# Four projections of an attention and FP4 feed-forward block on Trainium2: from three products of high and low halves to plain fp32 matmuls

## The chip, the cores and the metric

The kernel runs on one core of one Trainium2 chip. The metric is the device time of one execution in microseconds (us). TensorE does the matmuls, VectorE, ScalarE and GpSimd the elementwise work, and the transfers are issued by SyncE. In the rows PE is TensorE, DVE VectorE, ACT ScalarE, POOL GpSimd and SP SyncE; L630 is line 630 of the kernel before.

## What is computed

For 32 batches of 512 rows with 256 columns, all in fp32:

```python
mod = (silu(c) @ wmod).reshape(32, 6, 1, 256)        # sa, ca, ga, sb, cb, gb
h = layernorm(x) * (1 + ca) + sa
x = x + ga * (attention(h) @ Wo + bo)                # 16 heads of 16, relative position bias
h = layernorm(x) * (1 + cb) + sb
gate, up = fp4(h) @ fp4(w_gate).T, fp4(h) @ fp4(w_up).T      # 256 -> 704
x = x + gb * (fp4(silu(gate) * up) @ fp4(w_down).T)          # 704 -> 256
```

`fp4` scales blocks of 16 values by their largest magnitude and rounds each to one of 15 FP4 values, and `ga` and `gb` are kept at least 0.25 away from zero. The change touches the four products with Wo, w_gate, w_up and w_down.

## The kernel before, in words

**Order of the work.** Each engine has its program written out by hand, and they meet at semaphores. Work goes in iterations, one per batch, from -2 to 33; iterations 4 to 29 run in a hardware loop of two iterations (`iterations`). An iteration has 16 slots s, and each slot four positions j. At each of the 64 positions TensorE does the scores of one head and one block of 128 keys (L581 to L584, into a ring of two PSUM banks `ps_s`), and for another head of the next batch a matmul whose row maxima are wanted (L597 and L600, `maxima`, into a ring of three banks `ps_m`). ScalarE takes the exponential of the first (L779), VectorE the maximum of the second (L975). Once a slot, ahead of position 1, TensorE weighs the values with the exponentials (L618). All else is a job, with a fixed slot and position in `job_table`. The scores of TensorE's position use a bank that the exponential of two positions before must have left, the maxima one that the L975 of three positions before must have left.

**Jobs.** All jobs share two PSUM banks `ps_x` in turn. A job first waits for the last reader of the job two before it (`reader`), then for its own operands. Four slots are a group, and in a group each of these runs once, for the tiles of 128 rows of different stages: ctxT at position (0, 0), xqT (0, 1), wo (0, 3), g0 (1, 0), oT (1, 2), g1 (1, 3), hT0 (2, 0), hT1 (2, 1), g2 (2, 2) and down (3, 1). ctxT, xqT, hT0 and hT1 transpose the left operands, L680, L687, L695 and L698 to L699. wo is the output projection (256 columns), g0, g1 and g2 are chunks of gate and up side by side (512, 512 and 384 columns), down is the down projection (256 columns, six row tiles of the weights, the last with 64 rows). So there are 128 of each. Other jobs come once a batch: the transposes xT0 and xT1 of the normalised input (L649, slots 5 and 6), the query and key projections p0 to p3 (L656), the value projection v0 and v1 (L663) and the transposes of the maxima m0 and m1.

**The high and low halves.** For each left operand ScalarE copies the transposed tile from PSUM to an fp32r tile, the high half (L826, L830, L844, L847, L848). VectorE then subtracts it from the tile in PSUM, which gives the low half, also fp32r: `low_of` (L1044) at positions (0, 1) and (0, 2) for the output projection and for gate and up, and `low_of_hidden` (L1053, three instructions) at (2, 1) and (2, 2) for down. The weights are split in the same way once, in the set-up (L927, L928, L935 and L941 on VectorE, L745 and L750 on ScalarE). `product` then adds three matmuls per row tile, high by high, high by low and low by high (L630):

```python
terms = [(a, b, dt) for dt in range(tiles) for a, b in ((0, 0), (0, 1), (1, 0))]
for i, (a, b, dt) in enumerate(terms):
    m = mm(out, left[a][0:kn, dt, :], right[b][0:kn, dt, columns], start=i == 0, stop=i == len(terms) - 1)
```

The query, key and value projections are plain fp32 matmuls (`mm` on fp32 tiles) of two row tiles each.

**Around slots 4 and 5.** VectorE normalises the input x_in of a coming batch there: four bn_aggr (L990) at (4, 0), then, when GpSimd has made rstd (L1233), two L995 after the L975 of slot 4, position 2, and two after that of position 3. At position (5, 0) it takes the output projection with ga (L1065, L1068), at (5, 1) the u and h steps of g0 (L1106, L1112). GpSimd's queue in slot 4 is L1231, L1233, L1236, then x_mid plus a row (L1243) and three steps on the hidden tile (L1248, L1250, L1252). L649 of xT0 at (5, 1) waits for x_in and for L1065, the reader of wo's bank; L674 of oT at (5, 2) for L1112.

**Set-up.** Weights are loaded, quantised by VectorE and GpSimd, transposed by TensorE in 14 steps through three banks of PSUM (L554, L563) and copied by ScalarE; each bank has to be left by the high and the low half. VectorE waits on line 944 for three loads of the bias bands before L946.

Of the kernel before, what the change touches and what calls it, by code (L numbers as in the profile page):

```python
# [23 lines left out]
F32 = mybir.dt.float32  # L24
# [8 lines left out]
P = 128  # L33
# [211 lines left out]
def build(nc, x, wq, wk, wv, wo, bq, bk, bv, bo, rel, wg, wu, wd, c_t, wmod, cst, rows_dram, band_dram, parts_dram, out):  # L245
    with ExitStack() as ctx:
# [40 lines left out]
        ctx_h, ctx_l = sb("ctx_h", [P, DT, P], F32R), sb("ctx_l", [P, DT, P], F32R)  # L287
# [3 lines left out]
        xq_h, xq_l = sb("xq_h", [P, DT, P], F32R), sb("xq_l", [P, DT, P], F32R)  # L291
# [4 lines left out]
        hq_h, hq_l = sb("hq_h", [P, FT, P], F32R), sb("hq_l", [P, FT, P], F32R)  # L296
# [90 lines left out]
        w_o_raw = hidden[:].rearrange("p a n -> p (a n)")[:, 0:DT * D].rearrange("p (t n) -> p t n", t=DT)  # L387
# [28 lines left out]
        def _(sp):  # L416
# [11 lines left out]
            for dst, src in ((w_q[:], wq), (w_k[:], wk), (w_v[:], wv), (w_o_raw, wo)):  # L428
                load(dst, src.rearrange("(t p) n -> p t n", p=P))
# [94 lines left out]
        def _(pe):  # L524
# [199 lines left out]
        def _(act):  # L724
# [16 lines left out]
            for op in range(2):  # L741
                for kt in range(DT):
                    for n0, w in ((0, 4 * P), (4 * P, FF - 4 * P)):
                        act.wait_ge(su_pe, SP_["modT"] + job + 1)
                        A(gate_up(w_gu_h, kt, op, n0), from_bank(job, w), ACT.Copy).then_inc(su_act, 1)  # L745
# [18 lines left out]
            def emit(whole):  # L764
                it = whole
                n, par = it.n, it.par
                for s in range(16):
# [3 lines left out]
                    for j in range(4):  # L771
# [20 lines left out]
                        for slot, pos, kind in JOBS:  # L792
# [29 lines left out]
                            elif kind == "ctxT":  # L822
# [3 lines left out]
                                i = A(ctx_h[:].rearrange("p a q -> p (a q)"), ps[:, 0:D], ACT.Copy).then_inc(f1_act.sem, 1)  # L826
                            elif kind == "xqT":
                                ps = read_job(it, s, kind)
                                after(act, f2_dve, it.tile(s, 2), "h2")
                                i = A(xq_h[:].rearrange("p a q -> p (a q)"), ps[:, 0:D], ACT.Copy).then_inc(f2_act.sem, 1)  # L830
# [10 lines left out]
                            elif kind == "hT0":  # L841
                                ps = read_job(it, s, kind)
                                after(act, f3_dve, it.tile(s, 3), "gb")
                                i = A(hq_h[:, 0:4, :].rearrange("p a q -> p (a q)"), ps, ACT.Copy).then_inc(f3_act.sem, 1)  # L844
                            elif kind == "hT1":
                                ps = read_job(it, s, kind)
                                A(hq_h[:, 4, :], ps[:, 0:P], ACT.Copy).then_inc(f3_act.sem, 1)  # L847
                                i = A(hq_h[0:FR, 5, :], ps[0:FR, P:2 * P], ACT.Copy).then_inc(f3_act.sem, 1)  # L848
# [5 lines left out]
        def _(dve):  # L854
# [75 lines left out]
            job = 0  # L930
            for op in range(2):
                for kt in range(DT):
                    for n0, w in ((0, 4 * P), (4 * P, FF - 4 * P)):
                        dve.wait_ge(su_act, SA["w"] + job + 1)
                        step(v.tensor_tensor(gate_up(w_gu_l, kt, op, n0), from_bank(job, w),  # L935
                                             gate_up(w_gu_h, kt, op, n0).bitcast(F32), ALU.subtract))
                        job += 1
            for kt in range(FT):
                kn = P if kt < FT - 1 else FR
                dve.wait_ge(su_act, SA["w"] + job + 1)  # L940
# [377 lines left out]
```

## Time and profile before

| | |
|---|---|
| median of 3 runs | 3792.81 us (3792.51 to 3795.49) |
| span of the profiled execution | 3785.4 us (its total time isn't shown) |
| mean granted TensorE clock | 0.968 of full speed |
| TensorE matmul busy | 3473.1 us, 92% |
| TensorE weight load busy | 2040.4 us, 54% |
| VectorE busy | 3208.1 us, 85% |
| ScalarE busy | 1872.9 us, 49% |
| GpSimd busy | 1696.3 us, 45% |
| moved by DMA | 237.30 MB, 63 GB/s |

The span runs from the first to the last instruction of one execution taken by the profiler. Matmuls overlap in the array, and their ends are modelled, so the duration of one says less than the distance between the starts of two neighbours. "Idle" time in front of an instruction is put down to what released it last.

### The profile page before, as it was taken

To read this page: it belongs to the slowest core of one execution; us is meant where nothing else is said; L and a number is where in the kernel's file an instruction comes from. 1 tells how busy PE (TensorE), PEld (TensorE's weight loads), DVE (VectorE), ACT (ScalarE), POOL (GpSimd) and SP (SyncE) were. 2 spreads that over 40 slices of the span, in tenths; PEclk is the share of its full clock that TensorE was granted. 3 is DMA by queue.
4 is the path that set the end of the run, shared out by engine and by line. 5 is a ranking of instruction groups with operands and counts; after the bars stand their busy time and mean duration, and the time that the engine had idled before them with its cause. 6 is when DMAs were issued, how large, how long until landed. Compare 5 with 4: busy or idle time off the path is not lost.

```text
span 3785.4 us, 81397 instructions
## 1 busy us (share of the span) xinstructions
PE 3473.1 (92%) x22906; PEld 2040.4 (54%) x22906; DVE 3208.1 (85%) x7270; ACT 1872.9 (49%) x3800; POOL 1696.3 (45%) x1773
## 2 busy tenths in 40 slices
PE   1699999999999999999999999999999999999986
PEld 0245555555555555555555555555555555555554
DVE  7468888888888888888888888888888888888976
ACT  2265555545555455555554555555455545555541
POOL 2214544445454444444444445444445444444454
PEclk6799999999999999999999999999999999999997
DMA  3543323233332323332323432323333232333000
GB/s 98 97 83 70 73 50 67 50 65 74 73 62 59 58 54 73 75 73 50 67 46 69 74 72 59 59 56 60 72 73 65 60 55 53 73 75 66 20 22 12
DMA packets 199199, 237.30 MB, mean 63 GB/s; under 512 B 23424, under 2 KB 177568, under 8 KB 198736
## 3 DMA queue, kind: packets, MB, share of 16 engines
q1 hardware_dynamic: 198736, 231.64, 31.3%
q8 instruction: 228, 3.74, 0.4%
q14 instruction: 235, 1.93, 0.2%
HBM read 163.72 MB, written 67.31 MB: 61 GB/s over the span
## 4 chain that ended last, share of the span: by engine, by line
issue 46%; POOL 29%; PE 14%; DVE 6%; POOLq 2%; DMA 2%; SPq 1%; ACT 1%; DVEq 0%; ACTq 0%
POOL hidden L1250 5%; POOL hidden L1248 5%; PE ps_x L630 4%; POOL hidden L1274 4%; POOL parts L1219 3%; POOL proj L1212 3%; PE ps_o L618 2%; PE rings L581 2%; POOL ffn_in L1262 2%; POOL x_mid L1243 2%; POOL rstd L1260 2%; PE rings L597 1%; PE ps_x L656 1%; POOL hidden L1252 1%; POOLq L122 1%
## 5 line engine op out<-in xcount | busy, mean ns | idle before, releaser
L779 ACT ACTIVATE probs<-rings 128x512 f32<-128x512 f32 x2048 | 1208.2, 600 | 997.1 <-PE rings L584 964.5
L975 DVE TENSOR_REDUCE neg_max<-rings 128x1 f32<-128x512 f32 x2048 | 1366.0, 679 | 209.9 <-PE rings L600 205.0
L581 PE MATMUL rings<-q_rows,k_rows 121*128 121x512 bf16 x2048 | 797.6, 390 | 19.1 <-ACT probs L779 9.8
L597 PE MATMUL rings<-k_rows,q_rows 120*128 120x512 bf16 x2048 | 788.1, 385 | 28.4 <-DVE neg_max L975 17.4
L618 PE MATMUL ps_o<-probs,values 128*32 128x512 f32 x4096 | 545.9, 605 | 18.8 <-ACT probs L779 18.8
L581 PEld LDWEIGHTS rings<-q_rows,k_rows 121*128 121x128 bf16 x2048 | 200.3, 98 | 603.3 <-issue 400.2
L600 PE MATMUL rings<-band_m,rev 128*128 128x192 f16 (+1 forms) x2048 | 496.6, 242 | 0.0
L582 PE MATMUL rings<-band_t,rev 128*128 128x128 f16 x2048 | 454.2, 222 | 0.0
L1274 POOL TENSOR_TENSOR hidden<-hidden,inv 128x704 f32<-128x704 f32 x128 | 177.9, 1390 | 598.5 <-DVE inv L1038 598.5
L584 PE MATMUL rings<-band_t,rev 128*128 128x128 f16 (+1 forms) x2048 | 434.1, 212 | 0.0
L840 ACT ACTIVATE tanh<-ps_x 128x256 f32<-128x256 f32 (+1 forms) x384 | 140.4, 365 | 451.1 <-PE ps_x L630 451.1
L630 PE MATMUL ps_x<-w_gu_h,xq_h 128*128 128x512 f32 (+1 forms) x768 | 329.7, 429 | 19.3 <-DVE hq_l L1053 16.8
L584 PEld LDWEIGHTS rings<-band_t,rev 128*128 128x128 f16 x2048 | 203.2, 99 | 249.8 <-issue 9.5
L1248 POOL TENSOR_TENSOR hidden<-hidden,exp 128x704 f32<-128x704 f32 x128 | 215.5, 1684 | 229.4 <-DVE exp L1030 229.4
L630 PE MATMUL ps_x<-w_gu_l,xq_h 128*128 128x512 f32 (+1 forms) x768 | 296.3, 386 | 0.0
L630 PE MATMUL ps_x<-w_gu_h,xq_l 128*128 128x512 f32 (+1 forms) x768 | 295.8, 385 | 0.0
L630 PE MATMUL ps_x<-w_dn_h,hq_h 128*128 128x256 f32 (+1 forms) x768 | 240.4, 313 | 2.4 <-DVE hq_l L1053 2.4
L1269 POOL TENSOR_TENSOR ffn_in<-ffn_in,inv 128x256 f32<-128x256 f32 x128 | 79.4, 620 | 359.1 <-DVE inv L1038 359.1
L582 PEld LDWEIGHTS rings<-band_t,rev 128*128 128x128 f16 x2048 | 204.7, 100 | 54.4 <-issue 39.8
L597 PEld LDWEIGHTS rings<-k_rows,q_rows 120*128 120x128 bf16 x2048 | 197.9, 97 | 48.8 <-DVE neg_max L975 35.2
L1250 POOL TENSOR_TENSOR hidden<-hidden,exp 128x704 f32<-128x704 f32 x128 | 217.0, 1696 | 10.0
L630 PE MATMUL ps_x<-w_dn_l,hq_h 128*128 128x256 f32 (+1 forms) x768 | 216.1, 281 | 0.0
(180 smaller groups left out, 6815.0 us busy)
## 6 DMA issues: line engine op xcount, KB each, us to landing
parts_dram<-parts SPq DMA_DIRECT2D x128, 384.0 KB, 2.3
q_rows<-parts_dram SPq DMA_DIRECT2D x384, 128.0 KB, 4.5
k_rows<-parts_dram SPq DMA_DIRECT2D x384, 128.0 KB, 7.0
mod_rows<-mod_rows_dram SPq DMA_DIRECT2D x32, 640.0 KB, 5.3
x_in<-in_x SPq DMA_DIRECT2D x32, 512.0 KB, 8.8
x_mid<-in_x SPq DMA_DIRECT2D x128, 128.0 KB, 2.1
out<-x_mid SPq DMA_DIRECT2D x128, 128.0 KB, 1.7
probs<-in_wmod SPq DMA_DIRECT2D x1, 1536.0 KB, 8.0
```

Of the source, the lines that this page charges most:

```text
L581: mm(ps_s[:, bank, :], kr[0:ROW_MAX + 1, h, k0:k0 + P], qr[0:ROW_MAX + 1, h, :], start=True, stop=False)
L582: mm(ps_s[:, bank, k0:k0 + P], rev[:, 0, :], band_t[:, h, :], start=False, stop=False)
L584: mm(ps_s[:, bank, k0 + HALF:k0 + HALF + w], rev[:, 1, :], band_t[:, h, 0:w], start=False, stop=True).then_inc(scores_ready, 1)
L597: mm(ps_m[:, bank, :], q_rows[par][0:ROW_MAX, h, j * P:(j + 1) * P], k_rows[par][0:ROW_MAX, h, :], start=True, stop=False)
L600: mm(ps_m[:, bank, k0:j * P + P], rev[:, 2, :], band_m[:, h, c0:], start=False, stop=True).then_inc(mscores_ready, 1)
L618: m = mm(ps_o[32 * j:32 * j + 32, :], values[:, par, kb, h * VW:h * VW + 32], prob(u, j), start=kb == 0, stop=kb == NT - 1)
L630: m = mm(out, left[a][0:kn, dt, :], right[b][0:kn, dt, columns], start=i == 0, stop=i == len(terms) - 1)
L779: A(prob(s, j), ps_s[:, (4 * s + j) % RING_S, :], ACT.Exp).then_inc(exp_done, 1)
L975: v.tensor_reduce(neg_max[:, par, 4 * h + j:4 * h + j + 1], ps_m[:, (4 * h + j) % RING_M, :], AX.X, ALU.max, negate=True).then_inc(max_don ...
L1248: q.tensor_tensor(hid, hid, exp3[:], ALU.add).then_inc(f3_pool.sem, 1)
L1250: q.tensor_tensor(hid, hid, exp3[:], ALU.subtract).then_inc(f3_pool.sem, 1)
L1274: q.tensor_tensor(blocks(hid), blocks(hid), spread(inv3[:], FF // BLK), ALU.mult).then_inc(f2_pool.sem, 1)
```

## The change

Each of the three pairs of weight tiles and the three pairs of left tiles becomes one fp32 tile. `product` makes one fp32 matmul per row tile. ScalarE's copies stay and write fp32. VectorE's subtractions go, in the set-up and for every tile, and with them the names in the step lists; the waits of `wo`, `g0` to `g2` and `down`, and the readers of the banks of ctxT, xqT, hT0 and hT1, now point to ScalarE's copies. Wo is loaded straight into its tile.

```diff
-        w_o_h, w_o_l = sb("w_o_h", [P, DT, D], F32R), sb("w_o_l", [P, DT, D], F32R)
-        w_gu_h, w_gu_l = sb("w_gu_h", [P, DT, 2 * FF], F32R), sb("w_gu_l", [P, DT, 2 * FF], F32R)
-        w_dn_h, w_dn_l = sb("w_dn_h", [P, FT, D], F32R), sb("w_dn_l", [P, FT, D], F32R)
+        w_o = sb("w_o", [P, DT, D])
+        w_gu = sb("w_gu", [P, DT, 2 * FF])
+        w_dn = sb("w_dn", [P, FT, D])
...
-                    "ctxT": (f1_dve, "ctxl"), "wo": (f1_dve, "ga"), "xqT": (f2_dve, "xql"), "g0": (f2_dve, "h0"),
-                    "g1": (f2_dve, "h1"), "g2": (f2_dve, "h2"), "hT0": (f3_dve, "hql0"), "hT1": (f3_dve, "hql2"),
+                    "ctxT": (f1_act, "ctxT"), "wo": (f1_dve, "ga"), "xqT": (f2_act, "xqT"), "g0": (f2_dve, "h0"),
+                    "g1": (f2_dve, "h1"), "g2": (f2_dve, "h2"), "hT0": (f3_act, "hT0"), "hT1": (f3_act, "hT1r"),
...
-                            pe.wait_ge(su_dve, SD["lo"] + job - 2)
...
-                terms = [(a, b, dt) for dt in range(tiles) for a, b in ((0, 0), (0, 1), (1, 0))]
-                for i, (a, b, dt) in enumerate(terms):
+                for dt in range(tiles):
                     kn = P if dt < FT - 1 else FR
-                    m = mm(out, left[a][0:kn, dt, :], right[b][0:kn, dt, columns], start=i == 0, stop=i == len(terms) - 1)
+                    m = mm(out, left[0:kn, dt, :], right[0:kn, dt, columns], start=dt == 0, stop=dt == tiles - 1)
...
-                    after(pe, f1_dve, tile, "ctxl")
-                    m = product(ps[:, 0:D], (ctx_h, ctx_l), (w_o_h, w_o_l))
+                    after(pe, f1_act, tile, "ctxT")
+                    m = product(ps[:, 0:D], ctx_t, w_o)
...
-                    after(pe, f2_dve, tile, "xql")
-                    m = product(ps[:, 0:2 * w], (xq_h, xq_l), (w_gu_h, w_gu_l), DT, slice(2 * c, 2 * c + 2 * w))
+                    after(pe, f2_act, tile, "xqT")
+                    m = product(ps[:, 0:2 * w], xq_t, w_gu, DT, slice(2 * c, 2 * c + 2 * w))
...
-                    after(pe, f3_dve, tile, "hql2")
-                    m = product(ps[:, 0:D], (hq_h, hq_l), (w_dn_h, w_dn_l), FT)
+                    after(pe, f3_act, tile, "hT1r")
+                    m = product(ps[:, 0:D], hq_t, w_dn, FT)
...
-                        if at == (0, 1) and it.has_tile(s, 0):
-                            low_of(it, s, "ctxT", f1_act, f1_dve, it.tile(s, 0), ctx_h, ctx_l)
-                        if at == (0, 2) and it.has_tile(s, 1):
-                            low_of(it, s, "xqT", f2_act, f2_dve, it.tile(s, 1), xq_h, xq_l)
...
-                        if at in ((2, 1), (2, 2)) and it.has_tile(s, 2):
-                            low_of_hidden(it, s, j - 1)
```

## Rows read from the trace of the kernel before

**Rows 1.** The page, its first line: span.

```profile
span 3785.4 us, 81397 instructions
```

**Rows 2.** Line L458, SyncE's load of x_in: duration ns min/median/max, first and last start.

```profile
L458 SPq MOVE x_in<-in_x x26: 29/29/29, 573.8 to 3379.5; - x26
```

**Rows 3.** Windows: length, busy PE, PEld, DVE, ACT, POOL, PEclk, DMA share, GB/s.

```profile
1931.00:1948.00 17.00, 16.54 (x117) 9.70 (x115) 16.76 (x37) 7.59 (x16) 8.53 (x9) 1.00 0.06 17
...
1952.00:1955.40 3.40, 3.40 (x12) 2.41 (x11) 2.80 (x12) 0.65 (x2) 1.90 (x4) 0.51 0.01 2
...
1908.00:2021.00 113.00, 107.49 (x718) 63.43 (x718) 98.55 (x226) 57.62 (x118) 52.84 (x56) 0.98 0.32 64
```

**Rows 4.** Waits of PE from 400 to 3600 us: total us, times, longest.

```profile
PE ps_x L630 <- DVE ctx_l L1044: 16.0, 30, 0.9
PE ps_x L630 <- DVE hq_l L1053: 14.1, 15, 1.6
...
PE ps_x L680 <- DVE exp L1123: 6.7, 19, 0.4
```

**Rows 5.** Timeline of PE, products of halves: start us, length us, what, [idle].

```profile
2008.83 0.25 PE L600 MATMUL rings<-band_m,rev 128*128 128x192 f16 x1
2008.86 0.48 PE L630 MATMUL ps_x<-w_gu_h,xq_h 128*128 128x512 f32 x1
...
2010.34 0.39 PE L581 MATMUL rings<-q_rows,k_rows 121*128 121x512 bf16 x1
...
2013.98 0.42 PE L630 MATMUL ps_x<-w_gu_h,xq_h 128*128 128x384 f32 x1
...
2015.12 0.39 PE L581 MATMUL rings<-q_rows,k_rows 121*128 121x512 bf16 x1
...
2018.00 0.36 PE L630 MATMUL ps_x<-w_dn_h,hq_h 128*128 128x256 f32 x1
...
2020.50 0.39 PE L581 MATMUL rings<-q_rows,k_rows 121*128 121x512 bf16 x1
...
2025.72 0.25 PE L600 MATMUL rings<-band_m,rev 128*128 128x192 f16 x1
2026.30 0.36 PE L630 MATMUL ps_x<-w_o_h,ctx_h 128*128 128x256 f32 x1 [0.33 <-DVE ctx_l L1044]
...
2027.09 0.39 PE L581 MATMUL rings<-q_rows,k_rows 121*128 121x512 bf16 x1
```

**Rows 6.** Timeline of PE, plain fp32: a query and a value projection.

```profile
1966.76 0.25 PE L600 MATMUL rings<-band_m,rev 128*128 128x192 f16 x1
1966.84 1.91 PE L656 MATMUL ps_x<-h_t,w_q 128*128 128x512 f32 x4
1968.59 0.38 PE L581 MATMUL rings<-q_rows,k_rows 121*128 121x512 bf16 x1
...
2030.89 1.92 PE L663 MATMUL ps_x<-w_v,h_t 128*128 128x256 f32 x8
2032.65 0.38 PE L581 MATMUL rings<-q_rows,k_rows 121*128 121x512 bf16 x1
```

**Rows 7.** Timeline of DVE, POOL and PE in one burst; L1053: ns min/median/max.

```profile
1942.05 0.41 DVE L1044 TENSOR_TENSOR ctx_l<-ps_x,ctx_h 128x256 fp32r<-128x256 f32 x1
...
1943.91 3.51 DVE L995 TENSOR_SCALAR x_in<-x_in,mean_var,rstd 128x256 f32<-128x256 f32 x2
...
1943.82 1.70 POOL L1248 TENSOR_TENSOR hidden<-hidden,exp 128x704 f32<-128x704 f32 x1
...
1949.68 0.65 PE L649 MATMUL ps_x<-ident,x_in 128*128 128x128 f32 x4 [2.10 <-DVE exp L1065]
...
1951.54 0.81 PE L674 MATMUL ps_x<-ident,o_t 128*128 128x128 f32 x4 [0.58 <-DVE hidden L1112]
...
L1053 DVE TENSOR_TENSOR hq_l<-ps_x,hq_h x384: 226/292/692, 336.9 to 3777.8; 128x512 fp32r<-128x512 f32 x64, 64x128 fp32r<-64x128 f32 x64, 128x128 fp32r<-128x128 f32 x64
```

**Rows 8.** Waits of all engines from 60 to 100 us (set-up).

```profile
PE rings L554 <- DVE w_gu_l L935: 10.5, 1, 10.5
```

More of the change, by code:

```diff
@@ L286, in build @@
         denom = sb("denom", [P, NT, G4])
-        ctx_h, ctx_l = sb("ctx_h", [P, DT, P], F32R), sb("ctx_l", [P, DT, P], F32R)
+        ctx_t = sb("ctx_t", [P, DT, P])
         ffn_in = sb("ffn_in", [P, D])
@@ L290, in build @@
         scale2, inv2 = sb("scale2", [P, D // BLK]), sb("inv2", [P, D // BLK])
-        xq_h, xq_l = sb("xq_h", [P, DT, P], F32R), sb("xq_l", [P, DT, P], F32R)
+        xq_t = sb("xq_t", [P, DT, P])
         tanh = sb("tanh", [P, 2, CHUNK])
@@ L295, in build @@
         scale3, inv3 = sb("scale3", [P, FF // BLK]), sb("inv3", [P, FF // BLK])
-        hq_h, hq_l = sb("hq_h", [P, FT, P], F32R), sb("hq_l", [P, FT, P], F32R)
+        hq_t = sb("hq_t", [P, FT, P])
         rings = ctx.enter_context(nc.psum_tensor("rings", [P, RING_S + RING_M, S], F32))
@@ L330, in build @@
         f1_act = Steps(sem("f1_act"), "ctxT")
-        f1_dve = Steps(sem("f1_dve"), "ctxl ga res st ag xh amax scale inv exp magic add sub")
+        f1_dve = Steps(sem("f1_dve"), "ga res st ag xh amax scale inv exp magic add sub")
         f1_pool = Steps(sem("f1_pool"), "xplus eps rstd mul add xn q")
         f2_act = Steps(sem("f2_act"), "xqT tanh0 tanh1 tanh2")
-        f2_dve = Steps(sem("f2_dve"), "xql u0 h0 u1 h1 u2 h2 amax scale inv")
+        f2_dve = Steps(sem("f2_dve"), "u0 h0 u1 h1 u2 h2 amax scale inv")
         f2_pool = Steps(sem("f2_pool"), "xn")
-        f3_dve = Steps(sem("f3_dve"), "exp magic hql0 hql1 hql2 gb out")
+        f3_dve = Steps(sem("f3_dve"), "exp magic gb out")
         f3_pool = Steps(sem("f3_pool"), "add sub q")
@@ L386, in build @@
         inv_w = (scales[:, sum(NB):sum(NB) + NB[0]], scales[:, sum(NB) + NB[0]:])
-        w_o_raw = hidden[:].rearrange("p a n -> p (a n)")[:, 0:DT * D].rearrange("p (t n) -> p t n", t=DT)
         c031 = x_mid[:].rearrange("p t d -> p (t d)")[:, 0:2 * H]
@@ L427, in _ @@
             load(b_k[:], bk)
-            for dst, src in ((w_q[:], wq), (w_k[:], wk), (w_v[:], wv), (w_o_raw, wo)):
+            for dst, src in ((w_q[:], wq), (w_k[:], wk), (w_v[:], wv), (w_o[:], wo)):
                 load(dst, src.rearrange("(t p) n -> p t n", p=P))
@@ L744, in _ @@
                         act.wait_ge(su_pe, SP_["modT"] + job + 1)
[L745 removed]
+                        A(gate_up(w_gu, kt, op, n0), from_bank(job, w), ACT.Copy).then_inc(su_act, 1)
                         job += 1
@@ L749, in _ @@
                 act.wait_ge(su_pe, SP_["modT"] + job + 1)
-                A(w_dn_h[0:kn, kt, :], setup_a[0:kn, job % 3, 0:D], ACT.Copy).then_inc(su_act, 1)
+                A(w_dn[0:kn, kt, :], setup_a[0:kn, job % 3, 0:D], ACT.Copy).then_inc(su_act, 1)
                 job += 1
@@ L843, in emit @@
                                 after(act, f3_dve, it.tile(s, 3), "gb")
[L844 removed]
+                                i = A(hq_t[:, 0:4, :].rearrange("p a q -> p (a q)"), ps, ACT.Copy).then_inc(f3_act.sem, 1)
                             elif kind == "hT1":
                                 ps = read_job(it, s, kind)
[L847 to L848 removed]
+                                A(hq_t[:, 4, :], ps[:, 0:P], ACT.Copy).then_inc(f3_act.sem, 1)
+                                i = A(hq_t[0:FR, 5, :], ps[0:FR, P:2 * P], ACT.Copy).then_inc(f3_act.sem, 1)
             iterations(act, emit)
@@ L926, in _ @@
             step(v.tensor_copy(ind, csb[CR, C_IND:C_IND + S]))
-            step(v.tensor_copy(w_o_h[:], w_o_raw))
-            step(v.tensor_tensor(w_o_l[:], w_o_raw, w_o_h[:].bitcast(F32), ALU.subtract))
             mark("lo")
[L930 to L940, printed above, removed]
-                step(v.tensor_tensor(w_dn_l[0:kn, kt, :], setup_a[0:kn, job % 3, 0:D], w_dn_h[0:kn, kt, :].bitcast(F32),
-                                     ALU.subtract))
-                job += 1
             dve.wait_ge(loaded2, 48)
@@ L1038, in block_scales @@
                 v.reciprocal(inv, scale).then_inc(steps.sem, 1)
-            def low_of(it, s, kind, by_act, by_dve, u, high, low):
-                ps = read_job(it, s, kind)
-                after(dve, by_act, u, kind)
-                v.tensor_tensor(low[:].rearrange("p a q -> p (a q)"), ps[:, 0:D],
-                                high[:].rearrange("p a q -> p (a q)").bitcast(F32), ALU.subtract).then_inc(by_dve.sem, 1)
-            def low_of_hidden(it, s, part):
-                ps = read_job(it, s, f"hT{part}")
-                after(dve, f3_act, it.tile(s, 2), ("hT0", "hT1r")[part])
-                for k0, k1, kn in ((0, 4, P),) if part == 0 else ((4, 5, P), (5, 6, FR)):
-                    cols = (k0 - 4 * part) * P
-                    v.tensor_tensor(hq_l[0:kn, k0:k1, :].rearrange("p a q -> p (a q)"), ps[0:kn, cols:cols + (k1 - k0) * P],
-                                    hq_h[0:kn, k0:k1, :].rearrange("p a q -> p (a q)").bitcast(F32),
-                                    ALU.subtract).then_inc(f3_dve.sem, 1)
             def add_attention(it, s):
@@ L1286 @@
 SA = {"ident": 2, "mod": 4, "band": 5, "rel": 6, "w": 7, "end": 7 + 4 * DT + FT + 2}
-SD = {"silu": 2, "inv0": 6, "inv1": 9, "mrow": 25, "round0": 29, "round1": 33, "lo": 49,
-      "end": 49 + 4 * DT + FT + 5 + 2}
+SD = {"silu": 2, "inv0": 6, "inv1": 9, "mrow": 25, "round0": 29, "round1": 33, "lo": 47,
+      "end": 47 + 5 + 2}
 SO = {"div0": 4, "wq0": 6, "wq1": 7, "end": 7}
```

5 lines of the change are left out of this document (2 added, 3 removed).

## The prediction

> **What bounds the kernel now.** I read the span first, then one batch in steady state by windows, then the waits of TensorE, and last the timeline, because only that shows how far apart two matmuls start. The profiled span is 3785.4 us [rows 1]; its own total time isn't shown, and the median of the runs, 3792.81, lies 7.4 us above the span, which I keep as launch and end. A measurement of this kernel can't tell a change under about 0.2% (7.6 us) from none.
>
> A batch takes 112.2 us: 25 intervals from 573.8 to 3379.5 [rows 2]. In 113 us of it TensorE is busy 107.5 and VectorE 98.6 [rows 3], so TensorE is the bound, with VectorE close behind. TensorE's order is written out by hand, and it waits in few places. Two kinds matter. First, waits for low halves or for the last reader of a bank: 16.0 us for ctx_l, 14.1 for hq_l and 6.7 for the exp2 of L1123, 64 waits in 3200 us, which are 28.5 batches [rows 4]. Idle time is counted from a modelled end: where it says 0.33 us, the out projection starts 0.58 us after the matmul before it, where another product starts after 0.03 [rows 5], so each wait costs about 0.2 more. That makes 36.8 + 13 = 50 us, **1.8 us a batch**. Second, once a batch, the burst of slots 4 and 5: VectorE is busy 16.76 of 17 us [rows 3], two of its instructions on x_in (L995) take 3.51 us while GpSimd runs L1248 and what follows it, and TensorE then idles 2.10 us before L649 and 0.58 before L674 [rows 7]. Right behind this idle stretch the granted clock is 0.51 for 3.4 us, that is 1.2 GHz instead of 2.4 [rows 3], and TensorE is busy all through, so this costs up to 1.7 us. Together **up to 4.4 us a batch**.
>
> **The products on TensorE.** All from start to start, beginning with the maxima matmul L600 before them. With halves: a gate/up chunk of 512 columns, six matmuls, 2008.83 to 2010.34 = 1.51 us; out, six of 256 columns, 0.79 + 0.03 = 0.82; gate/up of 384, 1.14 + 0.03 = 1.17; down, eighteen of 256, 2.50 + 0.03 = 2.53 [rows 5]. The first chunk costs what the second does, but for what follows it, alike before and after. Per tile 2 x 1.51 + 0.82 + 1.17 + 2.53 = 7.54.
>
> Plain fp32 is in the trace too, as the same call on the same kinds of tiles: the query and value projections. Value makes four calls and leaves eight records, so a call runs as two instructions. Query, two calls of 512 columns, four instructions: 1966.76 to 1968.59 = 1.83 us. Value, eight of 256: 2030.89 to 2032.65 with the same 0.08 from L600 ahead of it, 1.84, so 0.230 each [rows 6]. After the change, then: a 512-column chunk 1.83; the 384-column one half way between 4 x 0.230 = 0.92 and 1.83, 1.38; out, 4 instructions, 0.92; down, 12, 2.76. The last weight tile of down has 64 rows, and that switch costs something: eighteen halves at the out projection's 0.79 / 6 would take 2.37 and took 2.50, and more is hidden by out's start-up share. For fp32 I take 0.2, bounds 0 and 0.3.
>
> Difference per tile: 2 x 0.32 + 0.10 + 0.21 + (2.96 - 2.53) = **+1.38 us**, bounds 1.2 and 1.5; four tiles a batch, **+5.5 us**. Columns and instructions both count: a 512-column fp32 instruction costs 0.46, a half one 0.25, and four of the first are dearer than six of the second. The page FP8 and Floating Point Precision of the Trainium skill (TensorE Precision Notes) says that true fp32 makes four passes through the array, which speaks against this change, since three products become four passes. The trace agrees in direction; what passes alone would give is a rival below.
>
> **What VectorE loses.** Per tile two low halves of L1044, 0.41 us each, and three of L1053, one of 0.69 and two near the median, 0.29 [rows 7]: 2.1 us a tile, some 1.7 where neighbours overlap, 7 a batch. VectorE doesn't bound the batch, so this counts only where TensorE waits for it.
> - Out, g2, ctxT: out now waits for ScalarE's copy alone, g2's bank comes free with ScalarE's copy of hT0, and the wait for L1123 shrinks as VectorE runs ahead. ScalarE is busy 57.6 of 113 us [rows 3], so its copies hide; without that cover each would cost its own 0.4. I take all **-1.8 us a batch**, bounds -1.0 and -2.1.
> - The burst. TensorE reaches L649 later by out and one chunk, 0.10 + 0.32 = 0.4 us, and that fills idle time. VectorE reaches L995 earlier by the two low halves at most, but it also needs the maxima of slot 4 from TensorE, so I give it 0.6. Its pair of L995 ran from 1943.91 to 1947.42, and GpSimd's L1248, 1.70 us long, had begun at 1943.82 [rows 7], with two more of its kind queued behind it. I read 3.51 us as each of the pair waiting out one of GpSimd's. Starting 0.6 earlier, the first of the pair meets the end of what GpSimd does before L1248, and the second still meets L1248. A later one of the four then meets L1252 instead, so I expect L1065, which frees L649's bank, only 0.2 us earlier. The idle time before L649 falls from 2.1 to 1.5, that before L674 stays, and the slow clock comes in half of the batches (-0.8). Sum 0.4 + 0.2 + 0.8 = **-1.4 us**, bounds 0 and -4.4.
> - New waits: none is added, so nothing new stands behind a waiting instruction on VectorE or ScalarE. SP and GpSimd issue what they did; Wo's load goes to another tile from the same place in the queue.
>
> Net per batch 5.5 - 1.8 - 1.4 = **+2.3 us**, in some 28 of the 32 batches (the first two are filled by DMA waits, the last two drain): +64 us.
>
> **Set-up and tail.** Fourteen low halves and two instructions for Wo go, and TensorE no longer stands 10.5 us for the first of them [rows 8]. But VectorE's next step, L946, needs the loads that line 944 waits for, which no half delays. I take -1 us, bounds 0 and -10. In the tail the chain runs through out and g0 about seven times; these grow by 0.4 us, by 0.8 where the clock is 1.2 GHz, and lose a low half of 0.4: +2 us, bounds 0 and +4. **Sum: 64 - 1 + 2 = +65, 3858 us.**
>
> **Rivals.**
> - *The burst dissolves (faster).* If VectorE gets through its first L995 pair without meeting L1248, no idle time is left in slots 4 and 5 and the clock stays at 2.4 GHz: 5.5 - 1.8 - 4.4 = -0.7 us a batch, -20 + 1, 3774. It decides when VectorE comes about 1.3 us earlier than 1943.91 rather than my 0.6, or when it wins against a GpSimd instruction that starts together with it. For: VectorE has 17 us without idle before, and they shrink by 1.7 or more. Against: L995 needs the rstd that GpSimd computes (L1233) shortly before L1248 in its own queue, so VectorE can't be far ahead of it. The page SBUF — State Buffer of the Trainium skill (SBUF: two separate sides) says that whichever of the two engines starts first holds the shared pair for the whole instruction while the other blocks; by it a slightly earlier VectorE could leave GpSimd waiting, which is this rival. In these rows VectorE is the loser.
> - *Half dissolves.* The idle time before L649 goes (-1.5), and some slow clock with it (-0.3): +0.5 us a batch, 3808.
> - *Nothing comes back.* The waits for halves become waits for ScalarE or the rings: 5.5 x 28 = +154, 3948. Against: ScalarE's load.
> - *The pass count rules.* Four against three makes 7.54 a tile to 10.05, +10 us a batch, less 3.2: +6.8, 3984. Against: rows 6 are the same instructions.
> - *It doesn't do what it says*, one instruction per call: VectorE would become the bound, below 3700. The query projection, the same call, all but excludes it.
>
> **Chances.** Forecast 0.60; half dissolves 0.15; burst dissolves 0.12; nothing comes back 0.10; pass count 0.02; other 0.01. The range runs from inside the dissolving case, 3782, over the half case to the forecast's upper end, where products and waits lie at their bounds (+1.7 us a batch): 3905. Faster by over 0.2%: the dissolving case and a part of the half case, 0.15. Within 0.2%: 0.08. Slower: 0.77.
>
> **What would show it.** In the profile after: four product records per 512-column chunk, and the next matmul 1.8 us after L600; out 0.9, down 2.9 or 3.0; VectorE's busy time lower by 215 to 265 us; no waits for halves; L649 still waits for L1065, by about 1.5 us. The forecast is wrong if L649 hardly waits and the granted clock is 1.0 all through, or if TensorE waits for ScalarE where it doesn't now.

## The result, and the profile after

| | before | after |
|---|---|---|
| median | 3792.66 us (3778.47 to 3795.49, 4 runs) | 3843.41 us (3840.68 to 3849.25, 4 runs) |
| span of the profiled execution | 3785.4 us | 3840.9 us (total 3842.7) |
| mean granted TensorE clock | 0.968 | 0.979 |
| VectorE busy | 3208.1 us, 85% | 3038.6 us, 79% |

The ratio of the times is 1.0143, with a 95% interval of 1.0125 to 1.0160: **slower by about 51 us** by the medians, and by 54 by the ratio. The prediction said 3858, +65. It kept the 7.4 us between span and median as launch and end; in the kernel after, the total of the profiled execution is only 1.8 us above its span.

The page of the kernel after, its span and its busy times with the number of instructions of each engine:

```profile
span 3840.9 us, 76153 instructions
...
PE 3600.2 (94%) x21114; PEld 1878.7 (49%) x21114; DVE 3038.6 (79%) x6614; ACT 1869.6 (49%) x3800; POOL 1688.3 (44%) x1773
```

Line L456 after, SyncE's load of x_in, with first and last start; it answers to [rows 2]:

```profile
L456 SPq MOVE x_in<-in_x x26: 29/29/29, 578.4 to 3430.8; - x26
```

25 intervals last 2852.4 us, **114.10 us a batch** where [rows 2] gave 112.23: +1.87 a batch, 46.7 us. The loads begin 4.6 us later, and from the last of them to the end of the span it takes 410.1 us instead of 405.9, 4.2 more. 46.7 + 4.6 + 4.2 is the whole 55.5 us of the two spans.

**The products.** Timeline of TensorE after (start us, length us); it answers to [rows 5]. The product's neighbours are the same as there:

```profile
2006.16 0.25 PE L596 MATMUL rings<-band_m,rev 128*128 128x192 f16 x1
2006.25 1.91 PE L622 MATMUL ps_x<-w_gu,xq_t 128*128 128x512 f32 x4
2007.99 0.38 PE L577 MATMUL rings<-q_rows,k_rows 121*128 121x512 bf16 x1
...
2011.55 0.25 PE L596 MATMUL rings<-band_m,rev 128*128 128x192 f16 x1
2011.63 1.48 PE L622 MATMUL ps_x<-w_gu,xq_t 128*128 128x384 f32 x4
2012.95 0.38 PE L577 MATMUL rings<-q_rows,k_rows 121*128 121x512 bf16 x1
...
2017.54 0.25 PE L596 MATMUL rings<-band_m,rev 128*128 128x192 f16 x1
2017.62 2.97 PE L622 MATMUL ps_x<-w_dn,hq_t 128*128 128x256 f32 x12
2020.53 0.39 PE L577 MATMUL rings<-q_rows,k_rows 121*128 121x512 bf16 x1
...
2028.23 0.25 PE L596 MATMUL rings<-band_m,rev 128*128 128x192 f16 x1
2028.31 1.05 PE L622 MATMUL ps_x<-w_o,ctx_t 128*128 128x256 f32 x4
2029.20 0.38 PE L577 MATMUL rings<-q_rows,k_rows 121*128 121x512 bf16 x1
...
1860.45 0.65 PE L641 MATMUL ps_x<-ident,x_in 128*128 128x128 f32 x4 [1.36 <-DVE exp L1024]
...
1862.31 0.66 PE L666 MATMUL ps_x<-ident,o_t 128*128 128x128 f32 x4 [0.58 <-DVE hidden L1071]
```

From the start of the maxima matmul to that of the scores behind the product, 1.83 us for a 512-column chunk, 1.40 for 384 columns, 2.99 for down and 0.97 for out. Per tile 2 x 1.83 + 1.40 + 2.99 + 0.97 = 9.02, against 7.54: **+1.48 us a tile, +5.9 a batch**. The last two lines belong to the burst below.

**The waits.** Waits of TensorE from 400 to 3600 us (total us, times, longest); they answer to [rows 4]:

```profile
PE ps_x L641 <- DVE exp L1024: 36.2, 27, 1.4
...
PE ps_x L666 <- DVE hidden L1071: 15.7, 27, 0.6
PE rings L577 <- ACT probs L771: 7.9, 12, 0.9
PE ps_x L672 <- DVE exp L1082: 2.6, 4, 0.7
```

The same view of the kernel before, four rows that did not stand above:

```profile
PE ps_x L649 <- DVE exp L1065: 57.0, 27, 2.1
...
PE ps_x L674 <- DVE hidden L1112: 10.9, 20, 0.6
PE rings L581 <- ACT probs L779: 8.7, 7, 1.3
PE rings L581 <- issue: 8.6, 5, 2.1
```

The two waits for low halves are gone, and that of L680 (now L672) for the exp2 has shrunk from 6.7 to 2.6 us. The once-a-batch wait of L649 (now L641) fell from 57.0 to 36.2 us, 2.1 to 1.3 each time; that of L674 (now L666) rose from 10.9 to 15.7. The two rows of the scores matmul L581 are one wait, and it stands at the jump back of the hardware loop: all 12 of its idle stretches come before the first scores of slot 0, once in two batches. Some are put down to ScalarE's probs and some to "issue", where TensorE waits for nothing that the profile shows. Together they are 17.3 us before. After, the row with "issue" is gone, but the other has 12 entries of 7.9 us: **the wait at the jump has halved, it has not gone**.

**Where the 1.87 us a batch are.** The views of waits count from a modelled end, so they miss short waits. The starts of the scores matmul (L581 before, L577 after) miss nothing: there is one at each of the 64 positions, and all 2048 are in both traces. The distance from each to the next, averaged over iterations 4 to 28, gives this change from before to after:

| positions | us a batch |
|---|---|
| the products: out 0.16, g0 0.31, g1 0.31, g2 0.23, down 0.48, each four times | +6.0 |
| waits for halves and for the banks' readers on VectorE: wo in slots 0 and 12 (-0.78, -0.25), g2 in slot 2 (-0.67), ctxT in slot 4 (-0.24) | -1.9 |
| the burst and the slow clock behind it: (5, 1) -0.86, (5, 2) -0.17, (5, 3) -0.48 | -1.5 |
| the loop's jump (15, 3) | -0.4 |
| all other positions, the largest hT0 in slot 10 (-0.14) | -0.3 |
| sum | +1.9 |

The price of a product is read where nothing else changes at its position. At (15, 3) the distance is 0.62 or 0.63 us in the iterations behind which the loop doesn't jump; where it jumps back it is 1.96 to 2.89 us before and 1.24 to 1.64 after. The wait of wo in slot 12, 0.25 us in every batch, stands in no view of waits, since it is as short as the modelled length of the matmul before it.

**The burst.** Timeline of VectorE and GpSimd after, one burst; it answers to [rows 7]:

```profile
1854.32 2.43 DVE L971 TENSOR_SCALAR x_in<-x_in,mean_var,rstd 128x256 f32<-128x256 f32 x2
...
1857.27 2.71 DVE L971 TENSOR_SCALAR x_in<-x_in,mean_var,rstd 128x256 f32<-128x256 f32 x2
...
1854.18 0.72 POOL L1196 TENSOR_TENSOR x_mid<-x_mid,mod_rows 128x256 f32<-128x256 f32 x1
1854.87 1.73 POOL L1201 TENSOR_TENSOR hidden<-hidden,exp 128x704 f32<-128x704 f32 x1
1856.68 1.68 POOL L1203 TENSOR_TENSOR hidden<-hidden,exp 128x704 f32<-128x704 f32 x1
1858.44 1.39 POOL L1205 TENSOR_TENSOR hidden<-hidden,scale 128x704 f32<-128x704 f32 x1
```

The first two of VectorE's four (L971, L995 before) meet the end of GpSimd's L1196 and then L1201; the later two meet L1203 and L1205. The pairs end at 1856.75 and 1859.98, 0.15 us after GpSimd's L1201 and L1205. In the burst of [rows 7] the later pair had taken 1.26 us, from 1947.95, and now it takes 2.71. That is the picture the prediction drew, and TensorE's idle time before L641 is 1.36 us in this burst.

**The clock.** Windows of the kernel after: a whole batch, its burst's aftermath, and one stretch in another batch (columns as in [rows 3]):

```profile
1843.00:1957.10 114.10, 110.92 (x660) 57.95 (x659) 93.24 (x207) 57.54 (x118) 52.18 (x55) 1.00 0.32 63
...
1862.00:1866.00 4.00, 3.69 (x19) 1.97 (x20) 3.40 (x13) 2.00 (x5) 1.73 (x4) 1.00 0.00 0
...
2089.00:2091.00 2.00, 1.42 (x10) 0.95 (x8) 1.86 (x5) 1.51 (x3) 0.00 (x0) 0.79 0.00 0
2091.00:2093.00 2.00, 2.00 (x8) 1.17 (x7) 1.50 (x6) 0.60 (x1) 0.87 (x3) 0.50 0.00 0
2093.00:2095.00 2.00, 2.00 (x6) 0.77 (x5) 1.22 (x5) 0.06 (x1) 1.33 (x2) 0.85 0.00 0
```

And the 25 batches of both kernels, one window each; of 25 before, 22 read 0.97 or 0.98 like the first line and 3 read 1.00 like the second:

```profile
573.80:686.00 112.20, 107.17 (x719) 63.26 (x716) 98.19 (x227) 57.66 (x118) 52.61 (x56) 0.98 0.33 63
910.50:1022.70 112.20, 104.80 (x709) 61.82 (x706) 96.85 (x225) 57.29 (x117) 51.14 (x55) 1.00 0.34 65
```

In the batch from 1843 TensorE is busy 110.9 us of 114.1 and VectorE 93.2, where [rows 3] gave 107.5 and 98.6 of 113, and right behind the burst, from 1862, the clock stays at 1.00. Of 25 batches after, 18 read 1.00 and 7 read 0.99. Where the clock still falls, behind the idle stretch of the burst, it falls to 1.2 GHz for as long as before: the last three lines of the fence above lose 0.42 + 1.00 + 0.30 = 1.7 us of full clock, as the 3.4 us at 0.51 in [rows 3] did. But it falls in 7 batches of 25 instead of 22. What decides this isn't shown. The distance at (5, 1), which holds the idle stretch before L641, is 2.62 to 2.65 us in all 25 batches, those with a fall and those without, and all 7 falls come after 2061 us. Run e10, with the same distance, has none in its profiled execution.

### The profile page after: what moved, and what is told of

The parts are those of the page before. It is cut to its first block, busy times and chain, and to the rows that moved or that the text cites. A ratio compares the mean times of both kernels' runs of the same rounds, so it can differ in the third digit from the quotient of the medians.

```text
span 3840.9 us, 76153 instructions
## 1 busy us (share of the span) xinstructions
PE 3600.2 (94%) x21114; PEld 1878.7 (49%) x21114; DVE 3038.6 (79%) x6614; ACT 1869.6 (49%) x3800; POOL 1688.3 (44%) x1773
## 4 chain that ended last, share of the span: by engine, by line
PE 79%; DVE 10%; issue 5%; DMA 2%; ACT 1%; POOL 1%; SPq 1%; DVEq 1%; ACTq 0%; POOLq 0%
PE ps_x L622 25%; PE ps_o L614 12%; PE rings L577 11%; PE rings L593 9%; PE ps_x L648 6%; PE rings L596 3%; PE ps_x L655 3%; PE rings L578 3%; DVE neg_max L951 2%; DVE x_in L971 2%; PE rings L580 2%; PE ps_x L666 2%; PE ps_x L687 2%; ACT probs L771 1%; DMA x_in<-in_x 1%
## 5 line engine op out<-in xcount | busy, mean ns | idle before, releaser
L577 PE MATMUL rings<-q_rows,k_rows 121*128 121x512 bf16 x2048 | 786.7, 384 | 10.2 <-ACT probs L771 9.1
L622 PE MATMUL ps_x<-w_gu,xq_t 128*128 128x512 f32 (+1 forms) x1536 | 689.6, 572 | 1.7 <-DVE hidden L1071 1.0
L577 PEld LDWEIGHTS rings<-q_rows,k_rows 121*128 121x128 bf16 x2048 | 198.6, 97 | 611.0 <-issue 391.7
L622 PE MATMUL ps_x<-w_dn,hq_t 128*128 128x256 f32 (+1 forms) x1536 | 383.6, 392 | 0.7 <-ACT hq_t L840 0.7
L622 PEld LDWEIGHTS ps_x<-w_gu,xq_t 128*128 128x128 f32 x1536 | 267.9, 194 | 211.4 <-issue 131.7
L1201 POOL TENSOR_TENSOR hidden<-hidden,exp 128x704 f32<-128x704 f32 x128 | 215.8, 1686 | 252.4 <-DVE exp L1006 252.4
L622 PEld LDWEIGHTS ps_x<-w_dn,hq_t 128*128 128x128 f32 (+1 forms) x1536 | 273.0, 190 | 86.5 <-issue 42.8
L1065 DVE SCALAR_TENSOR_TENSOR tanh<-tanh,ps_x 128x256 f32<-128x256 f32 (+1 forms) x384 | 151.0, 393 | 104.8 <-ACT tanh L832 103.8
L1203 POOL TENSOR_TENSOR hidden<-hidden,exp 128x704 f32<-128x704 f32 x128 | 215.1, 1681 | 10.0
```

The lines of the kernel that those rows point to most:

```text
L577: mm(ps_s[:, bank, :], kr[0:ROW_MAX + 1, h, k0:k0 + P], qr[0:ROW_MAX + 1, h, :], start=True, stop=False)
L622: m = mm(out, left[0:kn, dt, :], right[0:kn, dt, columns], start=dt == 0, stop=dt == tiles - 1)
L1201: q.tensor_tensor(hid, hid, exp3[:], ALU.add).then_inc(f3_pool.sem, 1)
L1203: q.tensor_tensor(hid, hid, exp3[:], ALU.subtract).then_inc(f3_pool.sem, 1)
```

## The experiments

The kernels ran in three groups of four, each group beside the kernel before on the same chip: e1 to e4 (its median 3789.35 us), e5 to e8 (3787.36) and e9 to e12 (3786.61). The period of a batch is in each case the distance between first and last start in the row of the x_in load, over 25.

### Products and subtractions apart

**e1_no_halves**: the kernel before, with VectorE's subtractions per tile taken out and the high half multiplied in the low one's place. Left out is thus the low half of each left operand.

```diff
-                    after(pe, f1_dve, tile, "ctxl")
-                    m = product(ps[:, 0:D], (ctx_h, ctx_l), (w_o_h, w_o_l))
+                    after(pe, f1_act, tile, "ctxT")
+                    m = product(ps[:, 0:D], (ctx_h, ctx_h), (w_o_h, w_o_l))
...
-                            low_of_hidden(it, s, j - 1)
```

> The kernel before, but the low halves of the left operands are neither made nor used (each product runs its six or eighteen half matmuls, with the high half in place of the low one; the weights keep both halves). TensorE's work is that of before, VectorE loses its subtractions, the products wait for ScalarE's copies. My theory (waits for halves cost 1.8 us a batch, the burst of slots 4 and 5 gives back little because GpSimd's instructions pace it): 2.0 to 2.6 us a batch less, 60 to 80 us, so 3715 to 3735. Rival A (VectorE's load is what costs, so the burst dissolves): 4 to 6 us a batch, below 3670. Rival B (those waits were hidden anyway): above 3780.

**e2_low_kept**: the kernel after, with the subtractions and their waits put back, their results unused.

```diff
-                    after(pe, f1_act, tile, "ctxT")
+                    after(pe, f1_dve, tile, "ctxl")
...
+                            low_of_hidden(it, s, j - 1)
```

> The changed kernel with VectorE's subtractions for every tile put back; their results aren't used, but the products and the readers of the banks wait for them as before the change. The matmuls are plain fp32. My theory (products dearer by 1.4 to 1.55 us a tile, partly paid by waits and the burst): nearly the whole price of the products shows, +5.5 to +5.9 us a batch over the kernel before, 3945 to 3965. Rival A (what VectorE and the waits give back is nothing; the change's cost is the products alone): as the changed kernel, about 3843. Rival B (the cost is in something other than the fp32 matmuls, such as the banks' readers): nearer to the kernel before.

Measured: e1 3740.06 us, ratio 0.9868 (0.9851 to 0.9884); e2 3885.44 us, 1.0253 (1.0236 to 1.0270). The four x_in rows make a table of periods:

| us a batch | with subtractions | without |
|---|---|---|
| three products | 112.23 (before) | 111.10 (e1) |
| plain fp32 | 115.26 (e2) | 114.10 (after) |

The subtractions cost 1.13 to 1.16 us a batch with either kind of product, and plain fp32 costs 3.0 with or without them, though TensorE gets 5.9 more to do. e2's theory expected the whole of TensorE's extra work to show, 60 us more than came at the least, and falls; e1 lies 5 us above the range of its own. In the waits of TensorE in e2 one sees a part of the reason:

```profile
PE ps_x L642 <- DVE exp L1042: 43.6, 27, 1.6
...
PE ps_x L623 <- DVE ctx_l L1021: 11.0, 12, 0.9
...
PE ps_x L623 <- DVE hq_l L1030: 4.8, 9, 1.3
```

The halves are still made and still waited for, yet the two waits are 15.8 us in 21 times, not 30.1 in 45 [rows 4]. TensorE, later by its dearer products, more often arrives when the halves are ready. By the starts of the scores, what wo in slots 0 and 12 and g2 in slot 2 take beyond their undisturbed distance falls from 1.76 us a batch to 1.16. So a part of the waits, a third by the starts, vanishes **because TensorE is later**, not because nothing is subtracted. In e1 it went the other way: with VectorE ahead and the products cheap, the ring of maxima makes a new wait, for L975 itself.

```profile
PE ps_x L649 <- DVE exp L1065: 49.8, 27, 1.9
PE rings L597 <- DVE neg_max L975: 24.4, 12, 2.7
```

24.4 us in 28.5 batches is 0.9 a batch, enough to account for the 5 to 25 us by which e1's gain of 49 us misses its theory.

### The burst

**e3_pool_later** (from the kernel before) and **e4_pool_later_fp32** (from the kernel after): in slot 4 GpSimd starts on the hidden tile only when VectorE has done the four x_in steps.

```diff
+                            if s == 4 and it.has(2):
+                                after(pool, a_dve, n + 2, "xh3")
                             after(pool, f3_dve, old, "magic")
```

> The kernel before with one more wait: in slot 4 GpSimd starts the three steps on the hidden tile (L1248, L1250, L1252) only when VectorE has done its four L995. My theory (VectorE's L995 is held by GpSimd's instructions, and the burst's idle time and the slow clock behind it follow from that): 2.3 + 0.5 us of idle time and 1.3 us of slow clock go, 3.5 to 4.1 us a batch, 3665 to 3690, the granted clock near 1.0 all through, L995 near 0.4 us each. Rival A (L995 is slow for a reason of its own): no gain, 3785 or more. Rival B (the hidden tile comes too late for hT0 in slot 6): a new wait of TensorE at L695, gain under half.

> The changed kernel with the same wait of GpSimd. My theory: what is left of the burst (1.5 us before the transposes of x_in, 0.7 before those of the context sums, 0.4 of slow clock) goes: 2.3 to 2.7 us a batch, 3765 to 3780. So the change costs more with the burst gone, +90 to +115 us against e3, since less idle time is there to be filled: the products' whole price less the 1.8 us of waits for halves. Rival A (the fp32 products' price is independent of the burst): +50 us against e3 as in the comparison measured. Rival B (L995 slow for its own reason): 3843.

Measured: e3 3716.23 us, 0.9809 (0.9792 to 0.9825); e4 3784.83 us, 0.9989 (0.9979 to 0.9999). One wait on GpSimd is worth 73 us to the kernel before, and 55 to 59 to the kernel after: it takes that one back to the time of the kernel before. Both gain less than their theories said, e3 by 26 us and e4 by 5. Line L995 in e3, VectorE's x_in steps, ns min/median/max:

```profile
L995 DVE TENSOR_SCALAR x_in<-x_in,mean_var,rstd x128: 399/405/414, 98.1 to 3335.6; 128x256 f32<-128x256 f32 x128
```

The same line before and after the change:

```profile
L995 DVE TENSOR_SCALAR x_in<-x_in,mean_var,rstd x128: 398/940/1845, 99.1 to 3409.6; 128x256 f32<-128x256 f32 x128
```

```profile
L971 DVE TENSOR_SCALAR x_in<-x_in,mean_var,rstd x128: 401/1237/1764, 96.9 to 3460.0; 128x256 f32<-128x256 f32 x128
```

Alone such an instruction takes 0.405 us, beside GpSimd up to 1.85. The page SBUF — State Buffer of the Trainium skill (SBUF: two separate sides) says that of VectorE and GpSimd the one that starts first has the shared pair for the whole instruction while the other blocks. The trace agrees: the long ones end with GpSimd's, and with GpSimd's steps moved away all 128 take 0.399 to 0.414 us. Over the 25 batches of e3 the granted clock is 1.00. The waits of TensorE in e3:

```profile
PE ps_x L674 <- DVE hidden L1112: 25.4, 27, 1.0
...
PE ps_x L630 <- DVE ctx_l L1044: 15.7, 29, 0.9
PE ps_x L695 <- DVE context L1020: 14.1, 28, 1.1
```

The wait of L649 has left the list, but that of L674 rose from 10.9 to 25.4 and one of L695 from 1.0 to 14.1. 14.5 + 13.1 = 28 of the 57 us come back at once, about the 26 us by which e3 missed its range. From e3 to e4 it is 69 us, under the 90 to 115 of the theory and over the 50 of the rival: 2.4 a batch (109.53 to 111.92), where from before to after it is 1.87. So at least 0.5 us a batch of the change's cost is absorbed only because the burst is there. It is a lower bound: the new waits of e3 absorb some too.

### One projection at a time

**e5_down_only**, **e6_gate_only**, **e7_out_only**: the kernel before, with one kind of product in fp32 and its subtractions gone. The edit for down:

```diff
-                    after(pe, f3_dve, tile, "hql2")
-                    m = product(ps[:, 0:D], (hq_h, hq_l), (w_dn_h, w_dn_l), FT)
+                    after(pe, f3_act, tile, "hT1r")
+                    m = plain(ps[:, 0:D], hq_h, w_dn_h, FT)
```

> The kernel before with the down projection alone as plain fp32 (the low halves of hidden not made; out, gate and up keep their halves; the low half of its weight is made in the set-up and not used). My theory, prices by stage from the changed kernel's trace: products +0.477 us a tile, 1.9 a batch; the wait of g2 for L1053 goes (0.64 a batch), the wait of ctxT for L1123 shrinks (0.3), the burst gives back 0.1 to 0.3: +0.7 to +0.9 a batch, 3808 to 3820. Rival (each fp32 product costs its instructions in full): +1.9 a batch, 3843.

> The kernel before with gate and up alone as plain fp32. My theory: products +0.314, +0.313 and +0.233 a tile, 3.4 us a batch; one low half of VectorE at (0, 2) goes; TensorE arrives 0.3 us later at the burst and 0.5 later at the waits behind g0 and g1: -0.9 to -1.4 a batch. Net +2.0 to +2.5, 3847 to 3862. Rival A (in full): +3.4, 3886. Rival B (the waits shrink whenever TensorE is later, whoever makes it later, down to the floor of the changed kernel): +1.0 a batch, 3820.

> The kernel before with the output projection alone as plain fp32. My theory: products +0.16 a tile, 0.64 us a batch; the waits of wo for L1044 in slots 0 and 12 go (0.79 + 0.23), so does 0.1 to 0.3 in the burst: -0.4 to -0.7 a batch, 3770 to 3778: faster than before. Rival (the wait moves to the next ring or bank, as at position (1, 0) of e1): 0 to +0.6 a batch, 3790 to 3808.

| | median us | ratio (95%) | TensorE's products, us a batch |
|---|---|---|---|
| e5, down | 3799.58 | 1.0032 (1.0019 to 1.0045) | 4 x (2.99 - 2.53) = +1.8 |
| e6, gate and up | 3815.24 | 1.0079 (1.0062 to 1.0096) | 4 x (2 x 0.32 + 0.23) = +3.5 |
| e7, out | 3759.12 | 0.9930 (0.9913 to 0.9946) | 4 x (0.97 - 0.82) = +0.6 |

+12, +28 and -28 us add up to +12; together they give +51. The parts are **not additive**. The periods are 112.76, 112.58 and 111.31 us, so of its products' price e5 gets back 1.3 us a batch, e6 3.1 and e7 1.5: 5.9 in all, where the whole change gets back 4.1. Each makes TensorE later or VectorE freer, and they fill the same idle time. Against their theories e5 came out 8 us under its range and e7 11 under. e6 was expected above 3847 by the theory and came out nearest to the rival's time. Its waits of TensorE (L656 is L649 of the kernel before):

```profile
PE ps_x L656 <- DVE exp L1072: 40.2, 27, 1.5
...
PE ps_x L630 <- DVE ctx_l L1051: 7.7, 12, 0.9
PE ps_x L637 <- DVE hq_l L1060: 5.2, 9, 0.8
```

Neither ctx_l nor hq_l was touched in e6 (the subtraction of xq was taken out, which leaves VectorE a little freer), and their waits fell from 30.1 to 12.9 us, that before the x_in transposes from 57.0 to 40.2. For e7 the same view explains why it is no sum either: the wait for hq_l rose from 14.1 to 24.0 us while that for ctx_l went.

**e9_out_pool**: e3 and e7 together.

> The kernel before with GpSimd's later start of e3 and the output projection alone as plain fp32 (e7). My theory: +0.64 us a batch of TensorE work, the waits of wo for L1044 go (0.77 + 0.23) and 0.2 of the waits in slots 5 and 6: -0.5 to -0.8 a batch against e3, 3692 to 3702, the fastest so far. Rival (the waits move on, as at g2 in e7): 3712 to 3730.

Measured 3708.39 us, 0.9786 (0.9770 to 0.9802), between its two theories: 78 us under its kernel before, where e3 is 73 under, so the edit that gained 28 us alone gains 5 here. Its waits for hq_l are 24.7 us, against 10.3 in e3, and eat nearly all that ctx_l's 15.7 had cost.

### The order of the terms, and the row count

**e8_late_low**: e3, with the matmuls of the high left half first and the wait for the low one moved behind them.

```diff
-                terms = [(a, b, dt) for dt in range(tiles) for a, b in ((0, 0), (0, 1), (1, 0))]
+                terms = [(0, b, dt) for dt in range(tiles) for b in (0, 1)] + [(1, 0, dt) for dt in reversed(range(tiles))]
                 for i, (a, b, dt) in enumerate(terms):
+                    if i == 2 * tiles:
+                        after(pe, *low_ready)
```

> All halves as in the kernel before, GpSimd's later start of e3, and in each product the matmuls with the high left half first, the wait for the low left half only before the last third (in down the last third runs over the row tiles in reverse). My theory: the waits of wo for L1044 in slots 0 and 12 shrink by the 0.47 us of four half matmuls: -0.5 to -0.7 us a batch against e3, 3695 to 3702; g2's wait (its bank's reader) stays. Rival (what is saved there comes back at the next wait for VectorE): as e3, 3716.

Measured 3733.15 us, 0.9862 (0.9845 to 0.9879): **slower** than e3 by 17 us, against its theory. The waits of TensorE:

```profile
PE rings L581 <- issue: 25.4, 12, 2.5
...
PE ps_x L632 <- DVE hq_l L1055: 14.5, 17, 1.7
...
PE ps_x L632 <- DVE ctx_l L1046: 4.7, 18, 0.5
```

The wait for ctx_l did shrink, from 15.7 to 4.7 us, but that for hq_l grew from 10.3 to 14.5, that at the loop's jump from 17.5 in e3 (12.5 as "issue", 5.0 put down to ScalarE) to 25.4, and down, with the 64-row terms now in the middle, lasts from 1907.97 to 1910.59, 2.62 us, where e3 has 2.51. 4.2 + 7.9 us and 0.11 four times a batch, 13 us in all, come to 25 against the 11 that the earlier start saves: 14 of the 17 us.

**e10_rows128**: the kernel after, with the last row tile of down run over 128 rows, the upper 64 filled with zeros on both sides. **e12_rows128_pool_fp32** is e4 with that, **e11_rows128_out_pool** is e9 with that.

```diff
-                    kn = P if dt < FT - 1 else FR
+                    kn = P
...
+            v.memset(w_dn[FR:P, FT - 1, :].bitcast(F32), 0.0)
+            v.memset(hq_t[FR:P, FT - 1, :].bitcast(F32), 0.0)
```

> The changed kernel with the last row tile of down at 128 rows, 64 of them zero in both operands, so that TensorE doesn't change the shape of its tile there. In the changed kernel the last three starts of down are 0.309, 0.320 and 0.308 us apart instead of 0.216. My theory (the switch costs this): -0.29 us a tile, -1.15 a batch; since TensorE then comes earlier at its waits, a fifth to a third of it comes back as idle time: 3815 to 3822. Rival A (full gain): 3809 to 3812. Rival B (the gaps aren't the switch): 3843.

> The changed kernel with GpSimd's later start and the last row tile of down at 128 rows. My theory: e4 has only 2.7 us of waits a batch, nearly none of them for VectorE, so the full 1.15 us a batch shows: -32 us against e4, 3750 to 3755. Rival (waits come back as in e10): 3760 to 3765.

> e9 with the last row tile of down at 128 rows. My theory: eighteen half matmuls lose 0.29 us a tile, 1.15 a batch, and a third comes back as waits for VectorE, whose load is unchanged: -0.8 a batch, 3668 to 3680. Rival (VectorE is by now as close to the bound, most of it comes back): no faster than e9.

Measured: e10 3810.20 us, 1.0062 (1.0045 to 1.0078); e12 3754.34 us, 0.9915 (0.9898 to 0.9931); e11 3695.79 us, 0.9763 (0.9745 to 0.9782), the fastest of all. Timeline of TensorE in e10, down:

```profile
1914.88 0.25 PE L596 MATMUL rings<-band_m,rev 128*128 128x192 f16 x1
1914.97 2.78 PE L622 MATMUL ps_x<-w_dn,hq_t 128*128 128x256 f32 x12
1917.58 0.38 PE L577 MATMUL rings<-q_rows,k_rows 121*128 121x512 bf16 x1
```

2.70 us where the kernel after has 2.99, with the same twelve instructions on more rows. **The change of the row count costs 0.29 us** in each down, 4 x 0.29 x 28 = 32 us in all, and e10 and e12 gain 27 and 28 of them over the kernels they are made from. e10's time is that of its rival A, the full gain, e12's is in the range of its theory, and e11's, 13 us under e9, lies between its theory and its rival. That it is the change and not the short matmuls themselves is seen in the kernel before, where down has three matmuls of 64 rows: the last ones start at 2019.74 (128 rows), then 2019.95, 2020.17 and 2020.29 (64 rows), and the next matmul at 2020.50. Inside the chain the distance is 0.12; the one between the second and the third short matmul is 0.12 too, and the excess of 0.28 lies at the two ends. In e11 down, from its first matmul on, goes from 2.49 us in e9 to 2.20 (1891.59 to 1893.79), but the gain is 13 us: the waits for hq_l rise again, from 24.7 to 30.3, and those at the jump from 17.5 to 21.4.

## Why the prediction was right, by its own steps

- **Products**, +5.5 us a batch: measured +5.9 to +6.0. The chunks were right (1.83 and 1.40 for 1.83 and 1.38), as it read them off the query and value projections. Out took 0.97, not 0.92. Down was 2.99 for 2.96: the sum was nearly right, with 0.2 for the switch of rows, and e10 measures 0.29 for it, inside the bounds. The page FP8 and Floating Point Precision of the Trainium skill (TensorE Precision Notes) gives four passes for true fp32; an estimate by that count alone makes 7.54 into 10.05, and the rows show 9.02.
- **Waits for halves**, -1.8: the starts of the scores give -1.9. The size holds, the reason only in part. The prediction put all of it down to the subtractions; e2 and e6 show that dearer products take a third to a half of these waits away by themselves (1.76 us a batch before, 1.16 in e2, 0.90 in e6). By the table of periods the subtractions are worth 1.15 a batch, and this includes what they do for the burst.
- **The burst**, -1.4: idle time before L641 from 2.1 to 1.3 (predicted 1.5), before L666 0.17 a batch more (4.8 us in 28.5 batches; "stays" was wrong), the slow clock in 7 batches of 25 instead of 22, where half was predicted. 15 x 1.7 us in 25 batches is up to -1.0. Together up to -0.73 + 0.17 - 1.0 = -1.6, and -1.5 by the starts. That the clock falls less often is a fact of this execution; no step of the prediction and no run says why, so its half was a guess that came near. The rival in which the burst dissolves needed VectorE to get past GpSimd; it didn't, and e4, where it is made to, shows what that gives: 3785 us, against the rival's 3774.
- **Not foreseen**: the wait at the loop's jump halved, -0.4 a batch, and small waits elsewhere went, -0.3. The prediction read the jump in no row. With them 6.0 - 1.9 - 1.5 - 0.4 - 0.3 is the measured +1.9. Why the jump got cheaper is open.
- **Set-up and tail**, +1 together: the x_in steps start 2.2 us earlier in the set-up (96.9 for 99.1), predicted 1. Outside the 25 intervals the span grew by 8.8 us, where the prediction has 2.3 for each of three more batches, -1 and +2: 7.9.
- **VectorE's busy time** falls by 169.6 us, not by 215 to 265. The removed groups alone sum to 254 in the view by lines, but in part they had overlapped their neighbours, and the x_in steps grew from 139.5 to 149.3 us.

The step that was mis-sized is thus the sum of what comes back, -3.2 a batch where -4.1 came (6.0 - 1.87), against products that were too small by 0.5. It was luck that the two errors have opposite signs: 14 us of the 65 remain.

## What to carry to other kernels

When a bound engine gets more work per step, subtract what its existing waits on other engines will absorb before adding the work up: here 5.9 us a batch of extra matmul time cost 3.0. Read what is absorbed from the distances between starts at fixed places of the program, since a view of waits leaves out the short ones. For the same reason, price edits to such an engine together and not one by one. Before trading precision tricks against each other, look for a pair of VectorE and GpSimd instructions that meet on SBUF once a batch: one wait put on GpSimd gave 73 us, more than the change cost.

## What the runs showed that I had not expected

- A change of the row count inside a chain of matmuls costs 0.29 us per fp32 down (2.99 against 2.70), and 0.29 with three products (2.49 in e9 against 2.20 in e11). It lies where the count changes, not in the short matmuls.
- The hardware loop's jump costs TensorE between 7.7 us in 12 times (e4) and 25.4 (e8), for bodies that differ in the order, number and type of the matmuls and in their waits. What sets it wasn't tried.
- Behind the burst the granted clock stayed at 1.00 in 18 batches of 25 with an idle stretch of 1.3 us, and in 3 of 25 with one of 2.1 us. The idle stretch alone doesn't decide it, since it is equally long in the 7 batches in which the clock fell.
